# Attention block and binary convolution: sign words kept on chip, planes formed in both halves, results between the second and third z

### What does this kernel compute?

```python
# layer 0: attention over the 1024 pixels of an image, then a 1x1 convolution, batch norm, residual
f = softmax(theta(x) @ phi(x));  y = f @ g(x)
z = batch_norm(Ww @ y + bw) * gamma0 + beta0 + x
# layer 1: binary 3x3 convolution of the signs, batch norm over all images, residual
y = conv3x3(sign(z), alpha * sign(weights), padding=1)
out = batch_norm(y) * gamma1 + beta1 + z
```

### Which lines change?

Signs are written by ScalarE as bytes of 16-bit words (the two channel blocks of a pixel share a word), even and odd columns apart, and VectorE turns them into `words`, kept on chip for all images. Three VectorE operations on 16-bit words form all four planes of an image, once in the first half and once again in the second; the planes are no longer stored and loaded, and GpSimd forms none. The joining of the products is one operation over 1024 elements; in the first half it stands between the second and third part of z. The second half's statistics come from the sum of that operation and a squaring on ScalarE in place of `bn_stats`. No z stays on chip in the first half; 3 + 17 images' z of block 1 are loaded during the second half into space that comes free, and 12 pass through a ring. ScalarE's order in a turn becomes signs, copies, squares.

```diff
-        def transform(eng, plane, par):
-            d = [img[:, par, :, 1:1 + H, k:k + W - 1:2] for k in range(4)]
...
-            return eng.tensor_tensor(v8[:, par, plane, :, 1:1 + H, :], left, right, op, saturate=False)
...
+            def make_words(b, par):
+                wait_alone(eng, sign_ready, 4 * (b + 1))
+                eng.tensor_scalar(words[:, b], raw[:, par], 0x0707, WORD_ZERO * 0x0101, ALU.bitwise_and,
+                                  ALU.bitwise_xor).then_inc(words_ready, 1)
+            def make_planes(b, slot):
+                rows = words[:, b].rearrange("p (r n) -> p r n", n=2 * RUN)
+                runs = words[:, b].rearrange("p (u n) -> p u n", n=RUN)
+                even, odd = rows[:, :, 0:WJ], rows[:, :, RUN + 1:2 * RUN]
+                eng.scalar_tensor_tensor(v_inner[:, slot, 0, 1:1 + H], even, float(PLANE_ZERO * 0x0101 - 2 * WORD_ZERO * 0x0101),
+                                         odd, op0=ALU.add, op1=ALU.add).then_inc(plane_ready, 1)
+                eng.scalar_tensor_tensor(v_inner[:, slot, 1, 1:1 + H], odd, float(PLANE_ZERO * 0x0101), even,
+                                         op0=ALU.add, op1=ALU.subtract).then_inc(plane_ready, 1)
+                eng.scalar_tensor_tensor(v_outer[:, slot, 1:1 + H].rearrange("p r q j -> p (r q) j"), runs[:, :, 1:RUN],
+                                         float(PLANE_ZERO * 0x0101), runs[:, :, 0:WJ],
+                                         op0=ALU.add, op1=ALU.subtract).then_inc(plane_ready, 1)
...
+            def results(half, i, b, bank):
+                wait_alone(eng, uv_ready[half], 2 * i + 2)
+                wait_alone(eng, conv_done[half], PLANES * (i + 1))
+                eng.scalar_tensor_tensor(
+                    s_all[:, b].rearrange("p (n e) -> p e n", e=2), psum[:, bank + 2:bank + 4], M_F,
+                    mm[:, :], op0=ALU.mult, op1=ALU.add,
+                    accum_out=sums[:, half, b]).then_inc(s_ready[half], 1)
...
# VectorE, a turn of the first half
                 if in_batch(b):
-                    for i in range(4):
...
+                    for i in range(2):
+                        z_part(i)
                 if in_batch(b - 2):
-                    results(0, b - 2, b - 2, [psum[:, 4 + a] for a in range(PLANES)])
+                    results(0, b - 2, b - 2, 4)
+                if in_batch(b):
+                    for i in range(2, 4):
+                        z_part(i)
+                if in_batch(b):
+                    make_words(b, par)
+                    wait_alone(eng, words_ready, b + 1)
+                    wait_count(eng, conv_done[0], PLANES * (b - 1))
+                    make_planes(b, par)
...
# VectorE, a turn of the output stages
+                    if half == 0 and in_batch(i + 2):
+                        wait_alone(eng, conv_done[1], PLANES * (i + 1))
+                        make_planes(b - 2, (r + 1) % 2)
+                    if half == 0:
+                        results(1, i, b, 4 * (r % 2))
...
                     eng.tensor_tensor(tout[:, r], tout[:, r], z, ALU.add).then_inc(out_ready, 1)
-                    if half == 0:
-                        results(1, i, b, [psum[:, 4 * (r % 2) + a] for a in range(PLANES)])
...
# GpSimd: the plane transforms go, the sums stay
-                    for plane in POOL_PLANES:
-                        transform(eng, plane, 1 - par).then_inc(v_pool, 1)
...
+                eng.tensor_tensor(mm[:, 0], m_part[0], m_part[1], ALU.add).then_inc(uv_ready[half], 1)
+                eng.tensor_tensor(mm[:, 1], m_part[0], m_part[1], ALU.subtract).then_inc(
                     uv_ready[half], 1)
...
# SyncE: planes are neither stored nor loaded
-                    eng.dma_start(v_dram[b - 1], v8[:, 1 - par].rearrange("p a k h w -> p (a k h w)").bitcast(u8)).then_inc(
-                        v_stored[1 - par], 16)
...
-                eng.dma_start(v_slot[r].rearrange("p a k h w -> p (a k h w)").bitcast(u8), v_dram[b]).then_inc(
-                    v_loaded[r], 16)
...
+                eng.dma_start(late_x[:, slot], z_dram[LATE_Y + slot, 1]).then_inc(late_x_loaded[slot], 16)
```

More of the change, by code:

```diff
@@ L38 @@
 u8 = mybir.dt.uint8
+i8 = mybir.dt.int8
 i16 = mybir.dt.int16
+u16 = mybir.dt.uint16
 ALU = mybir.AluOpType
@@ L59 @@
 PLANE_ORDER = (1, 2, 0, 3)
[L60 to L63, removed]
+HP = H + 2
+WORD_ZERO = 4
+RUN = WJ + 1
+WORDS = H * 2 * RUN
+PLANE_ZERO = 8
+LATE_Y, LATE_X = 3, 17
+RINGED = B - LATE_Y - LATE_X
 WEIGHT_STEPS = 14
@@ L74 @@
 WY_F = 1.0 / (Y_S * WW_S)
+U_S = 2.0**7
+M_F = 2.0**9 / U_S
 def wait_count(eng, sem, value):
@@ L142, in build @@
         mean_y = sb("mean_y", [P, 2], fp32)
[L143 to L146, removed]
+        sums = sb("sums", [P, KT, B, 1], fp32)
+        squares = sb("squares", [P, KT, B, 1], fp32)
+        pivot = sb("pivot", [P, KT, 2], fp32)
+        squared = stats_y.ap().rearrange("p a s -> p (a s)").bitcast(bf16)[:, 0:N]
+        tens = sb("tens", [P, 4], u8)
+        kfold = sb("kfold", [P, KT, PLANES + 2], fp32)
+        m_bias = sb("m_bias", [P, KT, 2], fp32)
         aggr = sb("aggr", [P, KT, 2], fp32)
@@ L202, in build @@
         yT = sb("yT", [P, 2 * NT, IC], fp16, pa)
-        pa.close()
-        s_all = sb("s_all", [P, B, N], i16)
[L207 to L217, removed]
+        ones = sb("ones", [P, 1], fp32, pa)
+        xmean = sb("xmean", [P, KT], fp32, pa)
+        xmean16 = sb("xmean16", [P, KT], fp16, pa)
+        y_shift = sb("y_shift", [P, 2], fp32, pa)
+        shift = sb("shift", [P, 2], fp32, pa)
+        den = sb("den", [P, 2], fp32, pa)
+        rden = sb("rden", [P, 2], fp32, pa)
+        pa.close()
+        mm = sb("mm", [P, 2, HALF], fp32)
+        m_part = (wproj.ap().rearrange("p a k b i -> p (a k b i)").bitcast(fp32)[:, 0:HALF], m_second[:, :])
+        sb("gap3", [P, 1024], u8)
+        v_outer = sb("v_outer", [P, 2, HP, 2, WJ], u16)
+        v_inner = sb("v_inner", [P, 2, 2, HP, WJ], u16)
+        zb = sb("zb", [P, 2, KT, N], fp32)
+        words = sb("words", [P, B, WORDS], u16)
+        s_all = sb("s_all", [P, B, N], i16)
+        late_x = words.ap().rearrange("p b n -> p (b n)").bitcast(fp32).rearrange("p (a n) -> p a n", n=N)
+        raw8 = raw.ap().rearrange("p s n -> p (s n)").bitcast(i8).rearrange(
+            "p (s r n k) -> p s r n k", s=2, r=H, k=KT)
+        outer8 = v_outer.ap().rearrange("p s r q j -> p (s r q j)").bitcast(fp8).rearrange(
+            "p (s r q j k) -> p s r q j k", s=2, r=HP, q=2, k=KT)
+        inner8 = v_inner.ap().rearrange("p s a r j -> p (s a r j)").bitcast(fp8).rearrange(
+            "p (s a r j k) -> p s a r j k", s=2, a=2, r=HP, k=KT)
+        tens8 = tens.ap().bitcast(fp8)
         zin = xb.ap().rearrange("p a k n -> p (a k) n")
@@ L287, in wcols, with plane_banks @@
             return slice(part * TAPS * C // parts, (part + 1) * TAPS * C // parts)
-        def transform(eng, plane, par):
-            d = [img[:, par, :, 1:1 + H, k:k + W - 1:2] for k in range(4)]
-            left, right, op = ((d[0], d[2], ALU.subtract), (d[1], d[2], ALU.add),
-                               (d[2], d[1], ALU.subtract), (d[1], d[3], ALU.subtract))[plane]
-            return eng.tensor_tensor(v8[:, par, plane, :, 1:1 + H, :], left, right, op, saturate=False)
+        def plane_banks(first):
+            return [psum[:, first + PLANE_ORDER.index(a)] for a in range(PLANES)]
         def b1_turns(eng, emit, last):
             pairs(eng, 0, last, emit, peel_front=4, peel_back=last + 1 - B)
-        RINGED = B - KEPT - LATE_B - LATE_C
+        ring_images = list(range(B - RINGED, B))
+        resident = list(range(LATE_Y)) + list(range(B - RINGED - 1, LATE_Y - 1, -1))
+        tail = [b for two in zip(ring_images, resident) for b in two] + resident[RINGED:]
         def output_turns(eng, half, emit):
@@ L309, in output_turns @@
             else:
[L310 to L313, removed]
+                for i, b in enumerate(tail):
+                    emit(i, b, i % 4, i // 4)
         @block.sync
@@ L414, in _ @@
                 if half == 0:
+                    eng.wait_ge(z_ready, 4 * B)
                     for r in range(4):
                         load_z(B - 1 - r, r, 0)
[L417 to L438, removed]
-                    eng.dma_start(out_v[b, half], tout[:, r]).then_inc(out_stored[r], 16)
[L440 to L445, removed]
@@ L447, in _ @@
-                output_turns(eng, half, turn_out)
+                    eng.wait_ge(wyb_done, 4 * B)
+                    eng.wait_ge(words_ready, B)
+                    for i in range(LATE_Y):
+                        eng.dma_start(late_y[:, i], z_dram[i, 1]).then_inc(late_loaded, 16)
+                    for slot in reversed(range(LATE_X)):
+                        if first_unread[slot] >= B - 2:
+                            load_late_x(slot)
+                for i, b in enumerate(range(B - 1, -1, -1) if half == 0 else tail):
+                    r = i % 4
```

(200 more changed lines are left out.)

114 lines of the change are left out of this document (26 added, 88 removed).

### Where does the old version spend its time?

How to read it: one execution, slowest core, us unless ns; L and a number is a source line. 1 busy time by engine, 2 the same in 40 slices (tenths; PEclk the granted TensorE clock), 3 DMA queues, 4 the chain that set the end, 5 groups by cost and what they waited for, 6 DMA issues and landing times.

```text
span 1555.0 us, 31057 instructions
## 1 busy us (share of the span) xinstructions
PE 1393.4 (90%) x9100; PEld 819.2 (53%) x9100; DVE 1353.8 (87%) x2100; ACT 1107.5 (71%) x1628; POOL 808.0 (52%) x584
## 2 busy tenths in 40 slices
PE   6999999999999999999999998688888888999930
PEld 3666666666666666666666665433333333444410
DVE  5888999898899899989989998698889898778877
ACT  5888888888888888888888777345555655444437
POOL 4443454454345345444434442168988888666620
PEclk9999999999999999999999999889999999999975
DMA  6988988888888888898888999679988997899989
GB/s 200 186 204 209 220 206 209 213 203 212 215 211 207 206 220 208 208 215 199 213 215 210 223 219 223 162 247 311 300 307 302 317 302 258 275 306 315 312 303 368
DMA packets 660741, 374.74 MB, mean 241 GB/s; under 512 B 606304, under 2 KB 607200, under 8 KB 660448
## 3 DMA queue, kind: packets, MB, share of 16 engines
q1 hardware_dynamic: 660704, 374.28, 87.7%
HBM read 131.01 MB, written 92.21 MB: 144 GB/s over the span
## 4 chain that ended last, share of the span: by engine, by line
PE 56%; DVE 14%; DMA 10%; issue 8%; POOL 7%; ACT 3%; SPq 1%; DVEq 1%; POOLq 0%; ACTq 0%
PE psum L986 19%; PE psum L912 12%; PE psum L914 11%; PE psum L913 11%; DMA v_scratch<-v 7%; POOL mm L497 5%; DVE v L294 3%; DVE zb L843 3%; POOL mm L496 2%; PE psum L958 2%; DVE s_all L815 1%; DVE p L716 1%; DMA pT<-p 1%; DVE p L712 1%; DMA out<-zb 1%
## 5 line engine op out<-in xcount | busy, mean ns | idle before, releaser
L712 DVE TENSOR_SCALAR_CACHE_REDUCE p<-psum 128x1024 f32<-128x1024 f32 x256 | 312.4, 1220 | 78.5 <-PE psum L986 78.3
L986 PE MATMUL psum<-tp 128*128 128x512 f16 x1536 | 373.8, 379 | 4.3 <-POOL tp L466 4.1
L716 DVE SCALAR_TENSOR_TENSOR p<-p,rden 128x1024 bf16<-128x1024 f32 x256 | 362.4, 1416 | 4.3 <-ACT p L547 3.8
L571 ACT ACTIVATE p<-psum,shift 128x1024 f32<-128x1024 f32 x256 | 284.7, 1112 | 88.7 <-DVE p L712 88.0
L547 ACT ACTIVATE p<-p,rden 128x1024 f16<-128x1024 f32 x256 | 293.9, 1148 | 72.1 <-DVE rden L695 70.9
L480 POOL TENSOR_TENSOR y<-y 128x256 f16<-128x256 f32 x128 | 97.3, 760 | 450.1 <-DVE y L726 450.1
L912 PE MATMUL psum<-pT,g 128*128 128x256 f16 x1024 | 279.0, 272 | 22.0 <-issue 19.9
L914 PE MATMUL psum<-pT,g 128*128 128x256 f16 x1024 | 279.1, 273 | 0.0
L913 PE MATMUL psum<-pT,g 128*128 128x256 bf16 x1024 | 279.0, 273 | 0.0
L1055 PE MATMUL psum<-v,wu 128*128 128x512 fp8e4 x1152 | 257.0, 381 | 4.6 <-DVE s_all L811 4.3
L986 PEld LDWEIGHTS psum<-tp 128*128 128x128 f16 x1536 | 147.6, 98 | 163.4 <-POOL tp L466 4.6
(11 more groups left out here) (126 smaller groups left out, 2385.4 us busy)
## 6 DMA issues: line engine op xcount, KB each, us to landing
xb<-x SPq DMA_DIRECT2D x32, 1024.0 KB, 7.1
out<-zb SPq DMA_DIRECT2D x64, 512.0 KB, 4.9
x<-x SPq DMA_DIRECT2D x31, 1024.0 KB, 5.9
xb<-z_scratch SPq DMA_DIRECT2D x43, 512.0 KB, 6.5
y_scratch<-y SPq DMA_DIRECT2D x32, 512.0 KB, 2.9
yb<-y_scratch SPq DMA_DIRECT2D x32, 512.0 KB, 9.1
z_scratch<-zb SPq DMA_DIRECT2D x16, 1024.0 KB, 9.7
v_scratch<-v SPq DMA_DIRECT2D x30, 544.0 KB, 9.7
```

The costliest lines, as they stand in the source:

```text
L571: eng.activation(p32[:, t % 2], S[t % 2].rearrange("p a n -> p (a n)"), ACT.Exp, bias=shift[:, t % 2:t % 2 + 1], scale=SCORE_F, accum_out= ...
L712: eng.tensor_scalar(p32[:, t % 2], S[t % 2].rearrange("p a n -> p (a n)"), -SCORE_F, None, ALU.mult, ALU.min, accum_out=shift[:, t % 2:t % ...
L716: eng.scalar_tensor_tensor(p16_lo[:, nt % RING], p32[:, nt % 2], rden[:, nt % 2:nt % 2 + 1], p16[:, nt % RING, 0], op0=ALU.mult, op1=ALU.s ...
L986: last = eng.matmul(S[t % 2][:, h], tp16[:, par, 0, stat, rows], tp16[:, par, 1, mov, h * HALF:(h + 1) * HALF], start=(stat == 0 and mov = ...
```

### How fast was the old version?

| what | value |
|---|---|
| time, median of 3 | 1558.05 us |
| the profiled execution's own time, and its span | 1556.84 us, 1555.0 us |
| busy over the span: TensorE, VectorE, ScalarE, GpSimd | 90%, 87%, 71%, 52% |
| 1050 to 1200 us (first half): TensorE, VectorE, GpSimd busy, DMA share | 128.27, 134.40, 127.13 us of 150; 0.89 |
| 1420 to 1480 us (second half): TensorE, VectorE, GpSimd busy, DMA share | 60.00, 49.48, 41.27 us of 60; 0.91 |
| from one image to the next in the second half (GpSimd L497 starts at 1405.55 and 1410.73) | 5.18 us |
| 1480 to 1555 us (tail): TensorE, VectorE, DMA share | 9.08, 53.60 us of 75; 0.88 |
| signs, ScalarE L605, 128x512 | 725 ns each |
| planes, L294, 128x1024: VectorE, GpSimd | 2387, 2606 ns each |
| v_scratch<-v, 544 KB, from issue to landing | 9.7 us |

### What was predicted before the run?

VectorE was taken to bound the first half, TensorE the second (5.18 us an image). 1558 + 10 + 72 - 10 + 2 = 1632, lowered to 1622 us; range 1528 to 1640, chance 0.62 slower.

### Did it help?

The kernel now needs 5.3% more time.

The changed kernel took 1640.4 us, the median of 4 runs (1640.02 to 1641.89), beside 1558.7 us for the kernel before (4 runs). The ratio is 1.0528, 95% interval 1.0504 to 1.0552: slower by 81.7 us. The profiled execution's span is 1638.2 us.

The account below looks back on a forecast made before the run.

Parts of the forecast that it names:

- Operations of the two engines that read two tensors from SBUF run one after the other: VectorE and GpSimd: add and second sum take 1.61 and 2.25 us when they meet, about 1.2 and 1.27 alone.
- First half, the step that failed: First-half turn: z, results, sign wait, words, planes and one GpSimd sum of 1.3 make 9.8 us against 9.46; 10 us more.
- Second half: VectorE's 5.0 us plus two sums of 2.5 that cannot overlap: 7.5 us an image instead of 5.18, 72 us more.
- Tail and pipeline: Tail loads fewer z and the first half has one turn less in its pipeline: 10 us less.
- Folding of offsets: The folding of the offsets adds about 2 us.
- Since some sums will fall into VectorE's waits, I say 1622: Some GpSimd sums fit into VectorE's waits, so the forecast is 1622 us instead of the summed 1632.
- The way to the other side: 16-bit operations run two words a cycle: planes 1.3 us, first-half turn 8.0, second half 6.3 an image, whole 1540 us.

### Why was the prediction wrong, and where its first-half sum failed?

The main cause of the slowdown: VectorE now forms all planes, in both halves, from two tensors in SBUF, at the moment when GpSimd adds and subtracts the products, also from two tensors in SBUF, and such operations of the two engines run one after the other. Each image so loses about 2.15 us of VectorE's time in each half. With GpSimd's sums cut to 8 of 512 elements and the rest replaced by writes that read nothing, the kernel (which does not compute the reference then) took 1527.9 us instead of 1640.4, less than the 1558.7 before the change. With nothing left out, but ScalarE's copies put before the signs in the first half, so that the sums run while VectorE reads PSUM or waits, that half took 287.7 us instead of 349.6. In the second half planes or sums alone fit beside TensorE's 5.2 us an image: with all but one row of the planes left out there, that half took 166.6 us instead of 214.7, and with the sums cut short 163.5.

A plane operation of 0.69 us took 1.76 beside a sum and 0.69 beside a write of 1008 16-bit elements. In this the traces agree with the Trainium skill, "SBUF — State Buffer", section "Who interferes with whom": a VectorE instruction with two SBUF inputs contends with a GpSimd instruction that reads SBUF, not with one that only writes it.

The forecast was 1622 us, with a range up to 1640; 1640.4 is just outside. That it came so near is luck: two errors of 22 us cancelled. The first half grew by 32.1 us where 10 were forecast, the second by 50.3 where 72 were. The miss is what was left: the tail gave 2.1 us of the 10 put down to it and the pipeline, and 10 more had been taken off for sums in VectorE's waits. Point by point:

- "Operations of the two engines that read two tensors from SBUF run one after the other", read from an add of 1.61 us beside a sum of 2.25: right. In the changed kernel the second inner plane takes 1.76 us where it takes 0.68 with GpSimd idle.
- First half, the step that failed: it let in one sum between the planes of a turn and gave 9.8 us, 10 us more in all. Two are let in. A sum waits behind one plane operation, the next plane operation waits behind that sum, and the second sum gets in the same way before the outer plane. The turn is 10.92 us. The second sum is 1.07 us of the 1.1 us missing; the rest cancels (the first sum costs 1.07 instead of 1.3, the wait for the signs is 1.79 with its hop instead of 1.5, words with the hop behind them 0.70 instead of 0.5, planes 2.35 instead of 2.5, results 1.20 instead of 1.3). (10.92 - 9.46) over 31 turns is 45 us, of which the stage kept 32.1: its first four turns took 34.2 us, 9.5 less than four of 10.92; the turns before averaged 9.55 us and not 9.46; and the part behind the start of the last turn is 1.1 us shorter.
- Second half: the mechanism was right, its size too large: 7.5 us an image and 72 us more forecast (32 times 2.32 would be 74), 6.81 us and 50.3 us more measured. The sum took durations of rows at face value, but an operation's successor starts about 0.1 us before its end: the add costs 1.14 and not 1.22, the results 1.18, the planes 2.35, the two sums 2.14 and not 2.5. The turn before had shown it: its three listed durations, 2.71, 1.45 and 5.64, come to 9.80 us, and it took 9.46.
- Tail and pipeline, "10 us less": the tail gave 2.1. In the first half, the end gave 1.1 and the first four turns 4.4 (34.2 us instead of 38.5 before). Folding of offsets, "about 2 more": the first z comes 3.0 us later, but over the five kernels that have this first stage it came at 1011.6 to 1015.6 us, so 3.0 can't be told from that spread.
- "Since some sums will fall into VectorE's waits, I say 1622": this took 10 us off a sum of 1632 and was wrong. In the first half no sum ran in the wait for the signs, because ScalarE takes the signs before it copies the products that the sums need. With the copies put first the sums do fall there, and the kernel took 1578.8 us.
- The way to the other side, "the 16-bit operations run two words a cycle", with planes in half the time: it did not come. 512 words take 0.69 us and 1024 take 1.22, as long as the add's 1024 fp32 elements (1.22 us). Its sum for the first half was also wrong: with planes at 1.3 instead of 2.5 the turn of 9.8 us becomes 8.6, not 8.0, so this way led to about 1558 us and not to 1540. It was the only way to a faster kernel that the forecast gave.

The place of the results between the second and third part of z costs another 35 us while the turn is VectorE's: moved behind the fourth part they fill the wait for the signs (0.58 us left of 1.79), and the kernel took 1605.3 us. That loss is one part of the 10.92 us turn, and the forecast's sum had it in (results 1.3 and a wait of 1.5, one after the other).

What stays open: whether the second half's loss can be avoided in a kernel that computes all of the reference, and whether the two gains of the first half (sums moved, results moved) add up. Neither was run; in the second half the sums can't start before the results have freed `mm`.

### What carries over to other kernels?

Before work is moved onto VectorE, list which of its operations have two inputs in SBUF and which GpSimd operations that read SBUF will be ready at the same time: their times add up, and more than one can be let in (here both sums, into three plane operations in a row). Then order the feeding engine so that GpSimd's work becomes ready while VectorE reads PSUM or waits; here a swap of copies and signs on ScalarE was worth 61.6 us. For sums over a chain, take start-to-start distances from the timeline and not the listed durations: 1.14 us and not 1.22 for an add.

### What did the runs show of the hardware that was not expected?

- The waiting operation is held until the other engine's has ended, however small it is itself: a plane operation on 16 elements took 1.24 us behind a GpSimd sum and 0.16 without; a GpSimd sum of 8 elements took 0.90 us behind a plane operation, and 0.20 at the shortest.
- A GpSimd write of 1008 16-bit elements (0.93 us) ran beside a two-input VectorE operation, which stayed at 0.69 us.
- TensorE's mean granted clock over 1050 to 1200 us of the changed kernel was 0.94. TensorE waits 3.0 us for the results in a turn, or 1.3 to 1.9 in the turn behind a slower group. Of two groups of 12 matmuls behind such a wait, one took 2.75 us (granted clock 1.00 from 1193.09 to 1195.60, the level of 2.4 GHz), the next turn's 4.44 (0.59 from 1204.00 to 1208.20, most of it at the level of 1.2 GHz). With ScalarE's copies put before the signs the wait was 0.9 us and the granted clock 1.00 from 1050 to 1290 us. The slower groups cost nothing here: VectorE set the turn, which stayed at 10.9 us with and without them.

```profile
1193.09 2.75 PE L1084 MATMUL psum<-v_outer,wu 128*128 128x512 fp8e4 x12 [2.98 <-DVE s_all L810]
...
1204.00 4.44 PE L1084 MATMUL psum<-v_outer,wu 128*128 128x512 fp8e4 x12 [2.99 <-DVE s_all L810]
```
